# Keeping all thirteen turned context tiles of a batch, and overlapping the last pairs of an attention step

### What is the reference?

```python
q = (xq @ Wq.T).reshape(B, SQ, NUM_HEADS, HEAD_DIM)          # B 16, SQ 64, 16 heads of 32
kv = (xkv @ Wkv.T).reshape(B, SKV, 2, NUM_HEADS, HEAD_DIM)   # SKV 1601, D 512
k, v = (kv[:, :, 0], kv[:, :, 1])
att = jax.nn.softmax(jnp.einsum('bxhd,byhd->bhxy', q, k) * scale, axis=-1)
x = jnp.einsum('bhxy,byhd->bxhd', att, v).reshape(B, SQ, H)
```

### Which lines change?

All 13 turned tiles of a batch are kept, so that both steps of a batch use them, and each tile is turned once; the turns are spread over the periods by `TURNS`. Keys go to 16 slots of one chunk each, taken again when a pair's scores are done. Scores, exponentials and turned probabilities all go by the same four chunks; the last chunk has three full tiles and one of 65 tokens, which are copied and subtracted in two parts. The orders on ScalarE and VectorE change a little. The context ring has four places. In the last step the probabilities turn into the three `proj` banks, and the next pair's scores are written chunk by chunk in between.

```diff
--- before.py
+++ after.py
...
 CHUNKS = [[0, 1, 2], [3, 4, 5], [6, 7, 8], [9, 10, 11, 12]]
-RING = 3
+RING = 4
 G = 4
 PAIRS = H // 2
-SBANKS = 4
-ET_LAST = 512 - P
-SB = (SKV + 1 - ET_LAST) // (SBANKS - 1)
-S_AT = [(SBANKS - 1 - j) * SB for j in range(SBANKS)]
-SBN = [SKV - S_AT[0]] + [SB] * (SBANKS - 1)
-SKVE = SKV + 1
-
-QUADS = [[NTILE - 1]] + [list(range(q, q + 4)) for q in range(NTILE - 5, -1, -4)]
-NQ = len(QUADS)
+SBANKS = len(CHUNKS)
+S_AT = [chunk[0] * P for chunk in CHUNKS]
+SBN = [sum(TOKENS[i] for i in chunk) for chunk in CHUNKS]
+KEYS = max(n + n % 2 for n in SBN)
...
-CT_TILES = 10
+LATE = ALL_PAIRS - PERIODS
+TURNS = [[0, 2, 2, 2], [3, 2, 2, 0]]
+FIRST_TURNS = [3, 3, 4, 0]
 FIRST = len(CHUNKS[0])
...
 PE_STEPS = [("scores", 0), ("turn", 0), ("keys", 0), ("probs", 0), ("turn", 1), ("keys", 1), ("probs", 1), ("probs", 2), ("turn", 2),
             ("values", 0), ("probs", 3), ("turn", 3), ("values", 1), ("mix", 0)]
-ACT_STEPS = [("products", 0), ("turn", 0), ("exp", 0), ("exp", 1), ("exp", 2), ("exp", 3), ("keys", 0), ("high", 0), ("turn", 1),
+ACT_STEPS = [("products", 0), ("turn", 0), ("exp", 0), ("exp", 1), ("exp", 2), ("keys", 0), ("turn", 1), ("exp", 3), ("high", 0),
              ("keys", 1), ("high", 1), ("high", 2), ("turn", 2), ("values", 0), ("high", 3), ("turn", 3), ("values", 1)]
-DVE_STEPS = [("max", 1), ("max", 0), ("max", 2), ("max", 3), ("turn", 0), ("keys", 0), ("low", 0), ("turn", 1), ("keys", 1),
+DVE_STEPS = [("max", 0), ("max", 1), ("max", 2), ("max", 3), ("turn", 0), ("keys", 0), ("turn", 1), ("low", 0), ("keys", 1),
              ("low", 1), ("low", 2), ("turn", 2), ("values", 0), ("low", 3), ("turn", 3), ("values", 1)]
-S_ORDER = [1, 0, 2, 3]
...
-def turned_chunk(s, i):
-
-    if s >= 2 * B:
-        return None
-    if s % 2 == 0:
-        return (s, i + 1) if i < PERIODS - 1 else None
-    return {1: (s, PERIODS - 1), 3: (s + 1, 0) if s + 1 < 2 * B else None}.get(i)
-
-
-TURNED = [(0, t) for t in CHUNKS[0]]
-TURNED_IN, PLACES, LAST_TURNED = {}, [place_of(0, 0) + x for x in range(FIRST)], {(0, 0): FIRST - 1}
+
+
+TURNED = [(0, t) for t in range(FIRST)]
+TURNED_IN = {}
 for _s in range(STEPS):
     for _i in range(PERIODS):
-        _to = turned_chunk(_s, _i)
-        TURNED_IN[_s, _i] = range(0)
-        if _to:
-            _tiles = CHUNKS[chunk_of(*_to)]
-            TURNED_IN[_s, _i] = range(len(TURNED), len(TURNED) + len(_tiles))
-            TURNED += [(_to[0] // 2, t) for t in _tiles]
-            PLACES += [place_of(*_to) + x for x in range(len(_tiles))]
-            LAST_TURNED[_to] = len(TURNED) - 1
-        if _s % 2 and _i < PERIODS - 1 and _s < 2 * B:
-            LAST_TURNED[_s, _i] = LAST_TURNED[_s - 1, _i + 1]
+        _n = 0 if _s >= 2 * B - 1 else TURNS[(_s + 1) % 2][_i] if _s else FIRST_TURNS[_i]
+        TURNED_IN[_s, _i] = range(len(TURNED), len(TURNED) + _n)
+        TURNED += [divmod(len(TURNED) + x, NTILE) for x in range(_n)]
 
 
 def turned_in(s, i):
     return TURNED_IN[s, i]
 
 
...
+KEY_SLOTS, _free = {}, list(range(PERIODS * SBANKS))
+for _s in range(2 * B):
+    for _i in range(PERIODS):
+        if _s:
+            _free += [KEY_SLOTS[_s - 1, _i, _c] for _c in range(SBANKS)]
+        for _q in range(PERIODS):
+            KEY_SLOTS[_s, _q, _i] = _free.pop(0)
...
-        cT_hi = sb("cT_hi", [P, DC, CT_TILES * P], F32R)
-        cT_lo = sb("cT_lo", [P, DC, CT_TILES * P], F32R)
-        k2 = sb("k2", [P, PAIRS, SKVE], F32R)
+        cT_hi = sb("cT_hi", [P, DC, NTILE * P], F32R)
+        cT_lo = sb("cT_lo", [P, DC, NTILE * P], F32R)
+        k2 = sb("k2", [P, PERIODS * SBANKS, KEYS], F32R)
...
+        def probs_bank(gp, u):
+
+            return s_ps[:, u, :] if gp < LATE else proj[((gp - LATE) * SBANKS + u) % BANKS][:, :]
...
+            def score(gp, j):
+
+                n = width(j)
+                k = k2[:, KEY_SLOTS[gp // PERIODS, gp % PERIODS, j], 0:n]
+                pe.matmul(s_ps[:, j, 0:n], qb_hi[:, gp % 2, :], k, start=True, stop=False)
+                pe.matmul(s_ps[:, j, 0:n], qb_lo[:, gp % 2, :], k, start=False, stop=True).then_inc(s_done, 1)
+
             def scores(gp):
 
                 p = gp % PAIRS
                 pe.wait_ge(qb_done, 8 * gp + 8)
                 if p % PERIODS == 0:
                     pe.wait_ge(low_done, before("keys", gp // PERIODS, PERIODS - 1, 1) + 1)
-                for j in S_ORDER:
+                for j in range(SBANKS):
                     if gp:
-                        pe.wait_ge(e_lo_done, (gp - 1) * NQ + j + 1)
-                    n = SBN[j] + SBN[j] % 2
-                    k = k2[:, p, S_AT[j]:S_AT[j] + n]
-                    pe.matmul(s_ps[:, j, 0:n], qb_hi[:, gp % 2, :], k, start=True, stop=False)
-                    pe.matmul(s_ps[:, j, 0:n], qb_lo[:, gp % 2, :], k, start=False, stop=True).then_inc(s_done, 1)
+                        pe.wait_ge(e_lo_done, (gp - 1) * SBANKS + j + 1)
+                    score(gp, j)
 
             def turn_probs(gp, u):
 
                 pe.wait_ge(exp_done, gp * SBANKS + u + 1)
-                for k, i in enumerate(QUADS[u]):
+                if gp >= LATE:
+                    n = (gp - LATE) * SBANKS + u
+                    if n < BANKS:
+                        pe.wait_ge(low_done, len(USES))
+                    else:
+                        pe.wait_ge(e_lo_done, LATE * SBANKS + n - BANKS + 1)
+                for k, i in enumerate(CHUNKS[u]):
                     n = TOKENS[i]
-                    mm = pe.transpose(s_ps[0:n, u, k * P:(k + 1) * P], e[:, i * P:i * P + n], ident[:, :])
+                    mm = pe.transpose(probs_bank(gp, u)[0:n, k * P:(k + 1) * P], e[:, i * P:i * P + n], ident[:, :])
                 mm.then_inc(et_done, 1)
 
...
+            scores(LATE)
+            for gp in range(LATE, ALL_PAIRS):
+                for u in range(SBANKS):
+                    turn_probs(gp, u)
+                    if gp + 1 < ALL_PAIRS:
+                        if u == 0:
+                            pe.wait_ge(qb_done, 8 * gp + 16)
+                        score(gp + 1, u)
+                mix(gp)
...
-            return k2[r:r + 64, 4 * (s % 2) + 2 * k + sub, tokens(chunk_of(s, i))]
+            return k2[r:r + 64, KEY_SLOTS[s, 2 * k + sub, i], 0:width(i)]
...
+        def prob_parts(u):
+
+            tiles = CHUNKS[u]
+            whole = [(0, n) for n in [sum(TOKENS[t] == P for t in tiles)] if n]
+            return whole + [(k, 1) for k, t in enumerate(tiles) if TOKENS[t] < P]
...
             def high(gp, u):
-                act.wait_ge(et_done, gp * NQ + u + 1)
-                act.activation(probs_to(u, 0), probs_out(u), ACT.Copy).then_inc(e_hi_done, 1)
+                act.wait_ge(et_done, gp * SBANKS + u + 1)
+                for k, n in prob_parts(u):
+                    ins = act.activation(probs_to(u, k, n, 0), probs_out(gp, u, k, n), ACT.Copy)
+                ins.then_inc(e_hi_done, 1)
...
+            for gp in range(LATE, ALL_PAIRS):
+                exp(gp, 0)
+                exp(gp, 1)
+                products(gp - 1)
+                high(gp, 0)
+                exp(gp, 2)
+                high(gp, 1)
+                exp(gp, 3)
+                high(gp, 2)
+                high(gp, 3)
...
             def low(gp, u):
-                dve.wait_ge(e_hi_done, gp * NQ + u + 1)
-                dve.tensor_tensor(probs_to(u, 1), probs_out(u), probs_to(u, 0).bitcast(F32), ALU.subtract).then_inc(e_lo_done, 1)
+                dve.wait_ge(e_hi_done, gp * SBANKS + u + 1)
+                for k, n in prob_parts(u):
+                    ins = dve.tensor_tensor(probs_to(u, k, n, 1), probs_out(gp, u, k, n), probs_to(u, k, n, 0).bitcast(F32), ALU.subtract)
+                ins.then_inc(e_lo_done, 1)
...
+            for j in range(SBANKS):
+                maxima(LATE, j)
+            for gp in range(LATE, ALL_PAIRS):
+                for u in range(SBANKS):
+                    low(gp, u)
+                    if gp + 1 < ALL_PAIRS:
+                        maxima(gp + 1, u)
+            denominators(B - 1)
```

More of the change, by code:

```diff
@@ L343, in width @@
             return n + n % 2
-        def tokens(c):
-            return slice(CHUNKS[c][0] * P, CHUNKS[c][0] * P + width(c))
+        def probs_bank(gp, u):
+            return s_ps[:, u, :] if gp < LATE else proj[((gp - LATE) * SBANKS + u) % BANKS][:, :]
         def before(kind, *key):
@@ L412, in queries @@
                     pool.tensor_tensor(qb_lo[to], q[rows, n % 2, k, :], qb_hi[to].bitcast(F32), ALU.subtract).then_inc(qb_done, 1)
-            pool.memset(cT_hi[:, :, CT_TILES * P - P + TOKENS[-1]:CT_TILES * P - P + TOKENS[-1] + 1].bitcast(F32), 0.0).then_inc(zeroed, 1)
-            pool.memset(cT_lo[:, :, CT_TILES * P - P + TOKENS[-1]:CT_TILES * P - P + TOKENS[-1] + 1].bitcast(F32), 0.0).then_inc(zeroed, 1)
+            pool.memset(cT_hi[:, :, NTILE * P - P + TOKENS[-1]:NTILE * P - P + TOKENS[-1] + 1].bitcast(F32), 0.0).then_inc(zeroed, 1)
```

(53 more changed lines are left out.)

### What does the profiler show before the change?

The page is one execution under the profiler, slowest core; times in us unless marked ns, Lnnn a source line. Parts: engine busy times, 40 slices in busy tenths (PEclk is TensorE's granted clock), DMA queues, the critical chain, the costliest instruction groups (busy, mean ns, idle before and its releaser), DMA issues. The chain is left out here.

```text
span 2447.8 us, 41661 instructions
## 1 busy us (share of the span) xinstructions
PE 2298.5 (94%) x16316; PEld 2205.8 (90%) x16316; DVE 1330.9 (54%) x2575; ACT 1209.7 (49%) x3078; POOL 545.0 (22%) x1417
## 2 busy tenths in 40 slices
PE   7999999999999999999999999999999584599995
PEld 6999999999999999999999999999999453499995
DVE  5566666565666666666666666656565368300002
ACT  2465656566655566556655565656665331111110
POOL 1022222222222222222222222222222256200001
PEclk9999999999999999999999999999999787799998
DMA  5111111121111111111111111112110350367773
GB/s 202 46 42 35 44 33 53 25 57 28 49 33 44 38 45 44 35 42 40 46 40 42 36 45 33 53 25 57 29 48 8 93 165 0 127 231 254 255 249 105
DMA packets 103826, 176.10 MB, mean 72 GB/s; under 512 B 15680, under 2 KB 26432, under 8 KB 103504
## 3 DMA queue, kind: packets, MB, share of 16 engines
q1 hardware_dynamic: 97488, 162.42, 21.1%
q0 software_dynamic: 6144, 11.02, 2.2%
HBM read 157.60 MB, written 15.79 MB: 71 GB/s over the span
## 5 line engine op out<-in xcount | busy, mean ns | idle before, releaser
L648 DVE TENSOR_TENSOR k<-proj,k 64x384 fp32r<-64x384 f32 (+1 forms) x512 | 293.0, 572 | 388.9 <-ACT k L587 381.6
L456 PE MATMUL proj<-wkv_hi,cT_hi 128*128 128x256 f32 (+1 forms) x1664 | 492.3, 296 | 8.3
L458 PE MATMUL proj<-wkv_hi,cT_lo 128*128 128x256 f32 (+1 forms) x1664 | 469.9, 282 | 0.0
L457 PE MATMUL proj<-wkv_lo,cT_hi 128*128 128x256 f32 (+1 forms) x1664 | 469.8, 282 | 0.0
L456 PE MATMUL proj<-cT_hi,wkv_hi 128*128 128x384 f32 (+1 forms) x1024 | 368.7, 360 | 0.1
L600 ACT ACTIVATE e<-s_ps,neg_max 128x406 f32<-128x406 f32 (+1 forms) x512 | 297.3, 594 | 116.4 <-DVE neg_max L662 108.0
L458 PE MATMUL proj<-cT_hi,wkv_lo 128*128 128x384 f32 (+1 forms) x1024 | 352.6, 344 | 0.0
L457 PE MATMUL proj<-cT_lo,wkv_hi 128*128 128x384 f32 (+1 forms) x1024 | 352.0, 344 | 0.0
L432 POOL TENSOR_TENSOR o<-av 128x64 f32<-128x64 f32 x128 | 41.1, 321 | 1363.8 <-PE s_ps L494 1316.2
L456 PEld LDWEIGHTS proj<-wkv_hi,cT_hi 128*128 128x128 f32 (+1 forms) x1664 | 310.5, 187 | 26.8 <-DVE cT_lo L643 26.8
L659 DVE TENSOR_REDUCE mx<-s_ps 128x1 f32<-128x406 f32 (+1 forms) x512 | 258.4, 567 | 113.5 <-PE s_ps L494 113.5
(11 more groups left out here) (176 smaller groups left out, 3568.6 us busy)
## 6 DMA issues: line engine op xcount, KB each, us to landing
w<-in_L_ffn_W_dram SPq DMA_DIRECT2D x64, 1024.0 KB, 7.6
ring<-in_ctx_dram SPq DMA_DIRECT2D x240, 256.0 KB
q<-q_dram POOLq DMA_DIRECT2D x128, 32.0 KB, 2.7
o_dram<-o SPq DMA_DIRECT2D x64, 64.0 KB, 1.7
ob<-o_dram SPq DMA_DIRECT2D x16, 256.0 KB, 3.2
disp<-zeros SPq DMA_DIRECT2D x1, 2560.0 KB, 16.1
xin<-disp SPq DMA_DIRECT2D x8, 320.0 KB, 7.0
eout<-y POOLq DMA_DIRECT2D x8, 320.0 KB, 3.1
```

What stands on the lines that cost most here:

```text
L456: pe.matmul(out, w_hi, m_hi, start=first, stop=False)
L457: pe.matmul(out, w_hi, m_lo, start=False, stop=False)
L458: return pe.matmul(out, w_lo, m_hi, start=False, stop=last)
L648: ins = dve.tensor_tensor(keys_to(s, i, k, sub, 1), keys_out(s, i, k, sub), keys_to(s, i, k, sub, 0).bitcast(F32), ALU.subtract)
```

### What were the times without the change?

| | before |
|---|---|
| median of 3 runs | 2447.89 us |
| profiled execution, own time | 2449.53 us |
| profiled execution, span | 2447.8 us |
| TensorE matmul, busy | 2298.5 us, 94% of the span |
| VectorE, busy | 1330.9 us, 54% |
| ScalarE, busy | 1209.7 us, 49% |
| mean granted TensorE clock | 0.972 |

### What did the forecast say?

The prediction took TensorE to set the pace through attention, with the other engines only waiting for it. Its terms summed to 19 + 25 + 6 = 50 us, giving 2398 us, with a range of 2388 to 2410 us.

### What happened to the run time?

New time over old: 0.9846, so faster.

| | before | after |
|---|---|---|
| median | 2447.94 us (4 runs, 2447.07 to 2448.88) | 2409.33 us (4 runs, 2408.63 to 2413.34) |
| ratio to before | | 0.9846, 95% interval 0.9829 to 0.9863 |
| profiled execution: own time, span | 2449.53, 2447.8 us | 2413.34, 2411.6 us |
| PE busy | 2298.5 us | 2264.0 us |
| DVE, ACT busy | 1330.9, 1209.7 us | 1313.4, 1200.2 us |

The kernel is faster by 38.6 us, 11 us less than the forecast sum of 50; the time lies at the upper edge of the range. The last two spans of time are read from the timelines of PE: in the first, 47.6 us were won, in the second 10.1 us lost. The run that was profiled after the change was the slowest of its four, so the medians differ by a little more (38.6 us) than the profiled runs do (36.2 us).

The account below looks back on a forecast made before the run.

Parts of the forecast that it names:

- The stall of TensorE's loads: In periods with a third turn, loads wait 27.1 us for a context tile's subtraction; 25 of the 27 us would go.
- The 48 turns: In the attention periods, context turns fall from 256 to 208 tiles at 0.43 us each; 19 us counted as won.
- The last step: In the last step, scores following bank by bank shorten ScalarE's wait; a pair falls from 8.77 to about 6.7 us, winning 6 us.
- The rival, that the interleaved order makes the last step long: Last step, early-queries test: interleaved order or lower clock costs the time; pair above 10 us, kernel 2405 us or more; no chance given.
- The way to a slower kernel that was named: ScalarE's and VectorE's new order frees banks late: 0.45 us in each of 124 periods, 56 us, 2454 us; slower's chance 0.03.

### Why the gain came, and why it was smaller than forecast

The kernel fell from 2447.94 to 2409.33 us because TensorE, which never pauses between the periods of attention, has less to do there and no longer waits: the 124 periods ahead of the last step became 47.6 us shorter. In the last step 10.1 us of that were lost again, because the next pair's scores now wait for queries that GpSimd splits too late.

**The stall of TensorE's loads.** The prediction took 25 of 27 us for this. The change copies the first keys and the second turned tile earlier on ScalarE and VectorE, and most periods no longer have a third turn. With the earlier copies alone, in the kernel before, the time was 2419.27 us, 28.1 us less, and the wait fell from 27.1 to 0.9 us. The mechanism was right, and the term 3 us small.

**The 48 turns.** The prediction took 19 us. From the kernel before with only the new order of copies (2419.27 us) to the kernel after with the old last step (2399.99 us) it is 19.3 us. That difference also holds the new chunks, key slots and the fourth place of the ring, which were not tried apart; but the length of periods leaves little for them, as one without turns lasts 12.93 us before and 12.96 us after, and a turn costs 0.42 us, so that 48 are 20 us.

**How the two share the gain depends on which comes first.** The new order ahead of fewer turns won 28.0 and then 19.6 us in the 124 periods. The other way round, fewer turns (with the new chunks and key slots) and the old order of copies won 38.5 us, and the new order 9.1 us more: the stall needs a third turn and the late copy together, and after the change only one period of each batch has three turns. Its wait was then 9.6 us in all. The forecast's 25 and 19 us hold for the first way of counting.

**The last step, the step that failed.** The prediction said that with scores following bank by bank only the last subtraction, one maximum and the negation would be left in ScalarE's wait, that a pair would fall from 8.77 to about 6.7 us, and 6 us would be won. The last step grew instead from 34.9 to 45.0 us. With the old last step put back, and the rest of the change kept, the kernel took 2399.99 us, 9.3 us less than with the new one. The forecast followed probabilities, scores and maxima, and left out the scores' other input: the queries, which GpSimd splits in 3.0 us, and begins only when it has summed the product of the pair before. In the old order that chain began as soon as the product with the values (the mix) was done, and the next scores came a whole pair later; in the new one the scores are wanted right after the first exponential, while the product's copy comes behind the second. TensorE stood idle 4.01 us in each of three pairs for it, 12.0 us in all, and a pair took 11.94 us. The Trainium skill (TensorE: Matmul & The Clock Gate, section "Step-by-step: what each phase is for") says that matmuls stay in program order and only weight loads are pulled ahead. For the matmuls this trace agrees: no turned probabilities ran ahead of the waiting scores, and ScalarE waited 4.22 us for the next of them.

That this chain is the cause was tested from two sides. With the queries split one pair earlier the kernel took 2396.45 us, the last step 30.3 us and a pair 6.69 us. With nothing but the product's copy moved ahead of the first two exponentials it took 2402.72 us, the last step 39.1 us, and TensorE waited 4.9 instead of 12.0 us. The rival, that the interleaved order makes the last step long, is out: TensorE's order and banks were the same in both as after the change.

With the early queries ScalarE's waits in a pair were 1.54 and 0.37 us, where the kernel before had 4.1 us, so the forecast's 6.7 us for a pair came out once the missing input was there in time. Even then the step won 4.6 us and not 6: its first three pairs, from first exponential to first exponential, won 5.5 us, but from the last pair's first exponential to the end of its mix it took 6.72 us where it had taken 5.76. Why that end became longer was not tested.

**The sum.** Forecast were 25 + 19 + 6 = 50 us. Measured were 28.1 + 19.3 - 9.3 = 38.1 us by these medians, against 38.6 us between the medians before and after. These three are differences from one kernel to the next, so that they add up is no test of them; what tests them is the length of periods and the waits. The way to a slower kernel that was named, banks freed too late in every period, did not come: the new order left 0.7 us of such waits.

**The clock's share.** In the last step the mean granted clock was 0.90 before, 0.78 after the change, and 0.94 with the early queries. Behind the 4.01 us of idle time a score matmul of 384 columns took 0.69 us, where it takes 0.34 us in the periods before, and the granted clock over the 4 us from there was 0.50, which is 1.2 GHz; it had fallen within the wait. The Trainium skill (TensorE: Matmul & The Clock Gate, section "What's actually happening") gives 1.2 GHz as the level after idling and 2.4 GHz as the busy one, and this trace agrees, with 0.50 here and 1.00 in the periods ahead. A pair took 5.25 us more than with early queries. In it TensorE was idle 4.70 instead of 1.35 us, and busy 7.24 instead of 5.34 us with the same work, at a mean clock of 0.71 instead of 1.00. In such a pair the low clock came with the wait and went with it; how much of the 5.25 us it made by itself was not isolated.

### What carries over to other kernels?

When a consumer is moved earlier in one engine's order, follow every input of it back, those made by an idle engine too: GpSimd was busy 23% of the span and still set the last step, because its own order put the queries behind a sum. Where a saturated engine waits for a buffer, look whose instructions stand ahead of the one that frees it; moving two copies in two lists gave 28 us here by itself. Where two parts of a change remove the same wait, try each alone: fewer turns with the old order of copies would have been credited with 38.5 of the 47.6 us of the periods, and with the new order in place with 19.6. A stretch without filler work lives by latency, so a new order for it is to be priced apart from the rest.

### What did the runs show of the hardware?

- A wait can come with slower matmuls behind it: after 4.01 us of idle time score matmuls took 0.67 to 0.69 us instead of 0.34, at a granted clock of 0.50. With the early queries TensorE was idle for 1.89 us up to 1851.60 us, and the mean clock was 0.61 over 1853 to 1857 us, though it was busy 3.79 us of them; with gaps of 0.5 and 0.7 us in the next two pairs it was 1.00.
- Eight GpSimd operations on 32 x 64 elements took 3.0 us (1.47 us for four, 0.37 us each), while one on 128 x 64 took 0.32 us: a quarter of the partitions did not make them shorter.
- Four transposes of 128 x 128 in TensorE's stream cost 0.42 us, though each is recorded with 0.27 us and the four together with 0.60 us; the length of a period gives the price, not the busy time.
